# An edge and weight preparation stage with casts moved to ScalarE, a product emptied block by block, and no wait for the last store of the stage behind it

## The edit

In the first stage ScalarE casts the gathered destinations, codes and low parts; VectorE subtracts the first row of the windows in one operation with a broadcast operand and forms the code with two multiply-adds. The variance product comes before `Wv Wo`, whose four blocks are emptied and reduced to maxima as each is made. TensorE takes the one-column products and the maxima first, then the bias rows, then the code transposes, two pairs to a bank; ScalarE empties a bank with one copy, after the high parts of `Wv Wo` and `W1`. The low table lies in another region. Two x tiles are loaded and their moments taken in the first stage. In the second stage the moments come after the next normalisation, and the score matrix `Wq Wk^T` is split in four pieces inside the loop. Its stores are waited for by VectorE in the attention stage instead of at the end of the block. `moments` and `root_of_variance` hold the instructions of before.

```diff
+                sp.wait_ge(prep_found, 2)
+                for b in range(2):
+                    sp.dma_start(xin[b], x_t[b]).then_inc(norm_x[b], 16)
...
                 sp.wait_ge(prep_turned, NJ)
-                for b in range(XR):
+                for b in range(2, XR):
                     sp.dma_start(xin[b], x_t[b]).then_inc(norm_x[b], 16)
...
+                pe.wait_ge(weights_diag, 2)
+                pe.wait_ge(weights_out, K)
+                for k in range(K):
+                    ins = pe.matmul(ps[:, 0, k * P:(k + 1) * P], onesq, vardiag[:, k], start=True, stop=True)
+                ins.then_inc(weights_made, 1)
+
...
                     ins.then_inc(weights_made, 1)
 
-
                 pe.wait_ge(weights_diag, 1)
-                pe.wait_ge(weights_out, K)
-                for k in range(K):
-                    ins = pe.matmul(ps[:, 0, k * P:(k + 1) * P], onesq, vardiag[:, k], start=True, stop=True)
-                ins.then_inc(weights_made, 1)
-                pe.wait_ge(weights_rep, 1)
-                for i in range(K):
-                    ins = pe.matmul(ps[:, 1, :], rep[BK][:, i], wt[:, WQ, i, :], start=(i == 0), stop=(i == K - 1))
-                ins.then_inc(weights_made, 1)
-                for i in range(K):
-                    ins = pe.matmul(ps[:, 2, :], rep[BV][:, i], wraw[:, WO, i, :], start=(i == 0), stop=(i == K - 1))
-                ins.then_inc(weights_made, 1)
                 for b in range(K):
                     for i in range(K):
                         ins = pe.matmul(ps[:, 3, b:b + 1], wt[:, WK, i, b * P:(b + 1) * P], bcols[:, BQ, i:i + 1],
@@ -390,20 +421,29 @@
                     ins = pe.matmul(ps[:, 3, K:K + 1], rep[BQ][:, i], bcols[:, BK, i:i + 1],
                                     start=(i == 0), stop=(i == K - 1))
                 ins.then_inc(weights_made, 1)
...
-                pe.wait_ge(weights_out, K + 2)
-                pe.wait_ge(prep_coded, 1)
-                for j in range(NJ):
-                    if j >= 2:
-                        pe.wait_ge(prep_kept, j - 1)
-                    rows_of = slice(j * P // G, (j + 1) * P // G)
...
-                    pe.transpose(ps[:, j % 2, P:P + PW], t_low[:, rows_of].rearrange("p r e -> p (r e)"),
-                                 ident[0:PW, 0:PW]).then_inc(prep_turned, 1)
                 pe.wait_ge(weights_max, 1)
                 pe.transpose(ps[0:8, 7, 0:P], wide[:], ident[:]).then_inc(weights_all, 1)
                 pe.wait_ge(weights_max, 2)
                 pe.matmul(ps[:, 7, P:P + 8], onesq[0:8], maxima[0:8], start=True, stop=True).then_inc(weights_all, 1)
+                for i in range(K):
+                    ins = pe.matmul(ps[:, 1, :], rep[BK][:, i], wt[:, WQ, i, :], start=(i == 0), stop=(i == K - 1))
+                ins.then_inc(weights_made, 1)
+                for i in range(K):
+                    ins = pe.matmul(ps[:, 2, :], rep[BV][:, i], wraw[:, WO, i, :], start=(i == 0), stop=(i == K - 1))
+                ins.then_inc(weights_made, 1)
+
+                pe.wait_ge(weights_out, K + 2)
+                pe.wait_ge(prep_coded, 1)
+                pe.wait_ge(prep_cast, 3)
+                for j in range(NJ):
+                    pair, half_of = divmod(j, 2)
+                    if pair >= 2:
+                        pe.wait_ge(prep_kept, pair - 1)
+                    rows_of = slice(j * P // G, (j + 1) * P // G)
+                    at = half_of * 2 * P
+                    pe.transpose(ps[:, pair % 2, at:at + PW], t_code[:, rows_of].rearrange("p r e -> p (r e)"), ident[0:PW, 0:PW])
+                    pe.transpose(ps[:, pair % 2, at + P:at + P + PW], t_low[:, rows_of].rearrange("p r e -> p (r e)"),
+                                 ident[0:PW, 0:PW]).then_inc(prep_turned, 1)
...
-                for j in range(NJ):
-                    g, s = divmod(j, SPAN)
-                    act.wait_ge(prep_turned, j + 1)
...
+                act.wait_ge(prep_gathered, 16 * QW + 16)
+                act.copy(t_dst.bitcast(F32), t_dst).then_inc(prep_cast, 1)
+                act.wait_ge(prep_found, 3)
+                act.copy(t_code, t_code.bitcast(I32)).then_inc(prep_cast, 1)
+                act.wait_ge(prep_found, 4)
+                act.copy(t_low, t_src).then_inc(prep_cast, 1)
...
+                def keep_codes(pair):
+                    n = min(2, NJ - pair * 2)
+                    act.wait_ge(prep_turned, pair * 2 + n)
+                    act.copy(codelow[:, :, 0].rearrange("p v (w g) -> p g v w", g=QW)[:, pair * 2:pair * 2 + n],
+                             ps[:, pair % 2, 0:n * 2 * P].rearrange("p (g v n) -> p g v n", g=n, v=2)[:, :, :, 0:PW]
+                             ).then_inc(prep_kept, 1)
+
+                PAIRS = (NJ + 1) // 2
                 act.wait_ge(weights_scales, 1)
-                for parts, raw, s in ((w12parts, wraw[:, W1], S_W1), (mparts, mraw, S_M)):
-                    act.activation(parts[:, 0], raw, ACT.Copy, scale=c(s)).then_inc(weights_high, 1)
+                act.activation(wvoparts[:, 0], wvoraw, ACT.Copy, scale=c(S_WVO)).then_inc(weights_high, 1)
+                act.activation(w12parts[:, 0], wraw[:, W1], ACT.Copy, scale=c(S_W1)).then_inc(weights_high, 1)
+                for pair in range(PAIRS):
+                    keep_codes(pair)
...
+                dve.wait_ge(mixrows_loaded, 16 * 4)
+                dve.wait_ge(weights_made, K + 1)
+                link(dve.tensor_tensor(scale_row, mixrows[:, SCALE], ps[:, 0, :], ALU.mult))
+                link(dve.tensor_tensor(mixrows[:, BO], mixrows[:, BO], mixrows[:, MEAN], ALU.subtract))
+                link(dve.tensor_tensor(mixrows[:, BO], mixrows[:, BO], scale_row, ALU.mult))
+                dve.tensor_tensor(rows[:, MIXC], mixrows[:, BO], mixrows[:, BIAS], ALU.add)
+
+                def wvo_block(a):
+                    dve.wait_ge(weights_made, K + 2 + a)
+                    link(dve.tensor_tensor(wvoraw[:, a, :], ps[:, 4 + a, :], scale_row, ALU.mult))
+                    dve.tensor_reduce(mx[:, 0, a:a + 1], wvoraw[:, a, :], AX.X, ALU.max, apply_absolute_value=True)
+
+                wvo_block(0)
+                for t in range(2):
+                    moments(dve, t)
+                wvo_block(1)
...
                 dst_f = t_dst.bitcast(F32)
                 dve.wait_ge(prep_gathered, 16 * QW + 16)
-                link(dve.tensor_scalar(t_code.bitcast(I32), t_src, 7, None, ALU.logical_shift_right))
-                link(dve.tensor_scalar(t_src, t_src, P - 1, None, ALU.bitwise_and))
-                link(dve.tensor_copy(t_code, t_code.bitcast(I32)))
-                link(dve.tensor_copy(dst_f, t_dst))
-                for g in range(QW):
-                    js = slice(g * SUBS, (g + 1) * SUBS)
-                    ins = dve.tensor_scalar(dst_f[:, js], dst_f[:, js], thr[0:PW, g:g + 1], None, ALU.subtract)
-                link(ins)
-                link(dve.tensor_scalar(t_far, dst_f, 0.0, float(WIN - 1), ALU.max, ALU.min))
-                link(dve.scalar_tensor_tensor(out=t_code, in0=t_code, scalar=float(WIN), in1=dst_f,
-                                              op0=ALU.mult, op1=ALU.add))
-                link(dve.tensor_tensor(t_far, dst_f, t_far, ALU.subtract))
-                link(dve.scalar_tensor_tensor(out=t_code, in0=t_far, scalar=FAR, in1=t_code,
-                                              op0=ALU.mult, op1=ALU.add))
-                dve.tensor_copy(t_low, t_src).then_inc(prep_coded, 1)
-                dve.wait_ge(mixrows_loaded, 16 * 4)
...
-                dve.wait_ge(weights_made, 2 * K + 1)
-                link(dve.tensor_tensor(mixrows[:, SCALE], mixrows[:, SCALE], ps[:, 0, :], ALU.mult))
-                dve.wait_ge(weights_made, 2 * K + 2)
-                link(dve.tensor_copy(wqbkrow, ps[:, 1, :]))
-                dve.sem_inc(weights_out, 2)
-                link(dve.tensor_tensor(mixrows[:, BO], mixrows[:, BO], mixrows[:, MEAN], ALU.subtract))
-                link(dve.tensor_tensor(mixrows[:, BO], mixrows[:, BO], mixrows[:, SCALE], ALU.mult))
-                link(dve.tensor_tensor(rows[:, MIXC], mixrows[:, BO], mixrows[:, BIAS], ALU.add))
-                for a in range(K):
-                    ins = dve.tensor_tensor(wvoraw[:, a, :], ps[:, 4 + a, :], mixrows[:, SCALE], ALU.mult)
-                link(ins)
-                dve.wait_ge(weights_made, 2 * K + 3)
-                link(dve.tensor_tensor(bvorow, ps[:, 2, :], mixrows[:, SCALE], ALU.mult))
-                dve.wait_ge(weights_made, 2 * K + 4)
-                link(dve.tensor_copy(cg[:, 0, :], ps[:, 3, 0:K]))
-                link(dve.tensor_copy(c(BQBK), ps[:, 3, K:K + 1]))
...
+                dve.tensor_scalar(t_code.bitcast(I32), t_src, 7 - (WIN - 1), ~(WIN - 1), ALU.logical_shift_right, ALU.bitwise_and
+                                  ).then_inc(prep_found, 1)
+                wvo_block(2)
+                dve.wait_ge(prep_found, 3)
```

(131 more changed lines are left out.)

2 lines of the change are left out of this document (removed).

## The program it belongs to

```python
xn = layernorm(x)                                   # x is 3750 x 512, float32
# graph branch: two GCN convolutions over 123,750 edges (src, dst sorted by dst)
# attention branch
q, k, v = xn @ Wq + bq, xn @ Wk + bk, xn @ Wv + bv
att = softmax(q @ k.T)
out = v * (att / (1e-9 + att.sum(rows))).sum(columns)[:, None]
out = (out @ Wo + bo - bn_mean) * rsqrt(bn_var + 1e-5) * bn_scale + bn_bias
x = x + graph(xn) + relu(out) + xn
x = x + fp8_linear(layernorm(x))                    # scaled by the largest value
```

## Where the time went without the edit

| what | value |
|---|---|
| median of 3 runs | 1919.33 us |
| profiled execution, its own time | 1918.67 us |
| its span | 1916.9 us |
| TensorE busy over the span | 1834.0 us (96%) |
| VectorE busy over the span | 1359.4 us (71%) |
| 58.6 to 82.4 us: VectorE busy, TensorE busy, granted clock | 19.35 us, 12.04 us, 0.50 |
| 97.5 to 177.0 us (79.5 us): TensorE busy, VectorE busy, granted clock | 79.50 us, 70.77 us, 1.00 |

### Profiler output for the unedited kernel

One profiled execution on the slowest core, in us unless ns is written; L12 is line 12 of the kernel. 1 busy time (PEld: TensorE's weight loads), 2 busy tenths in 40 slices (PEclk: granted clock), 3 DMA queues, 4 the chain that ended last, 5 costly groups with the idle time before them and its releaser, 6 DMA issues. The chain is left out here.

```text
span 1916.9 us, 35068 instructions
## 1 busy us (share of the span) xinstructions
PE 1834.0 (96%) x11930; PEld 952.7 (50%) x11935; DVE 1359.4 (71%) x3614; ACT 806.7 (42%) x2133; POOL 576.3 (30%) x714
## 2 busy tenths in 40 slices
PE   7699999999999999999999999999999999999945
PEld 4455555555555555554544444444454444444422
DVE  5897899999999999997244333333333888778888
ACT  2334788888888888885211111111110000000037
POOL 4022455555555555561000000000001222222223
PEclk9699999999999999999899999999999999999979
DMA  7153011111111111111012111111112444443339
GB/s 253 44 173 114 23 43 46 51 51 44 42 43 43 43 42 43 43 43 65 19 65 64 64 67 67 66 62 62 62 62 90 144 140 140 146 148 128 136 46 131
DMA packets 57018, 151.40 MB, mean 79 GB/s; under 512 B 15809, under 2 KB 16065, under 8 KB 56882
## 3 DMA queue, kind: packets, MB, share of 16 engines
q1 hardware_dynamic: 35682, 110.41, 16.3%
q10 hardware_dynamic: 16416, 29.89, 4.9%
q0 software_dynamic: 4784, 9.34, 3.3%
HBM read 97.04 MB, written 52.58 MB: 78 GB/s over the span
## 5 line engine op out<-in xcount | busy, mean ns | idle before, releaser
L1039 PE MATMUL ps<-regionA,regionZ 128*128 128x512 f16 (+1 forms) x2880 | 607.9, 361 | 2.5 <-DVE regionZ L1541 1.9
L1387 POOL TENSOR_SCALAR regionB<-col,regionB 128x128 f16<-128x128 f16 x469 | 353.2, 764 | 270.2 <-PE ps L1049 255.5
L1039 PEld LDWEIGHTS ps<-regionA,regionZ 128*128 128x128 f16 x2880 | 257.9, 98 | 252.4 <-issue 1.6
L896 PE MATMUL ps<-regionA,regionZ 128*128 128x512 f16 x1682 | 370.3, 380 | 2.1 <-DVE regionZ L1766 2.1
L896 PE MATMUL ps<-regionB,regionZ 128*128 128x512 f16 x1682 | 367.8, 379 | 0.0
L896 PEld LDWEIGHTS ps<-regionA,regionZ 128*128 128x128 f16 x1682 | 164.8, 98 | 201.6 <-DVE regionZ L1766 2.6
L896 PEld LDWEIGHTS ps<-regionB,regionZ 128*128 128x128 f16 x1682 | 164.6, 98 | 192.4
L1520 DVE TENSOR_SCALAR regionB<-col,regionB 128x128 f16<-128x128 f16 x938 | 217.2, 272 | 0.0
L1690 DVE SCALAR_TENSOR_TENSOR regionZ<-ps,f_z,rows 128x512 f32<-128x512 f32 x30 | 22.5, 751 | 273.3 <-PE ps L910 264.2
L1256 ACT CAST regionB<-ps 128x240 f16<-128x240 f32 x469 | 166.9, 356 | 100.9 <-PE ps L1049 98.6
L1517 DVE TENSOR_TENSOR regionB<-col,regionB 128x240 f16<-128x240 f16 x469 | 197.4, 421 | 0.3 <-issue 0.3
(11 more groups left out here) (261 smaller groups left out, 2057.0 us busy)
## 6 DMA issues: line engine op xcount, KB each, us to landing
regionZ<-counts_dram SPq DMA_DIRECT2D x59, 960.0 KB, 4.7
counts_dram<-regionB SPq DMA_DIRECT2D x30, 928.0 KB, 3.7
regionZ<-in_x ACTq DMA_DIRECT2D x56, 256.0 KB, 2.7
mix_dram<-regionZ SPq DMA_DIRECT2D x30, 256.0 KB, 2.7
regionZ<-mix_dram ACTq DMA_DIRECT2D x30, 256.0 KB, 3.0
out<-regionZ ACTq DMA_DIRECT2D x28, 256.0 KB, 2.1
out<-regionZ POOLq DMA_DIRECT2D x28, 256.0 KB, 4.9
regionA<-in_W SPq DMA_DIRECT2D x3, 1024.0 KB, 14.2
```

Of the source, the lines that this page charges most:

```text
L896: ins = pe.matmul(ps[:, b, :], cbuf[:, b, i, :], y[:, i, h, :], start=(i == 0 and h == 0), stop=False)
L1039: ins = pe.matmul(ps[:, 2 + g % SB, 0:n], gparts[:, b, l, k, :], xparts[:, r, k, a:a + n], start=(k == 0 and l == 0 and r == 0), stop=(k = ...
L1387: ins = pool.tensor_scalar(lowhot[:, u % RING, q], col16[:, 0:P], column(low, t, u, q), None, ALU.is_equal)
```

## On the chip

The kernel now needs 0.59% less time.

The changed kernel takes 1907.40 us in the median of 4 runs (1905.48 to 1908.11), the kernel before 1918.59 us in 4 runs: a ratio of 0.9941 (95% interval 0.9924 to 0.9958), 11.2 us less. The profiled execution of the changed kernel is the fastest of the four (1905.48 us, span 1903.7 us), that of before took 1918.67 us (span 1916.9 us); so the two traces differ by 13.2 us, 2 us more than the medians.

The account below looks back on a forecast made before the run. VectorE's long chain set the first stage's end, with TensorE next. Gains of 7.9 us there, 1.5 us of moments and 1.7 us of store wait sum to 11 us: 1908.5 us, range 1904 to 1914.5 us.

Parts of the forecast that it names:

- the order across the engines in the first stage: First stage: VectorE has the maxima at about 56 us, its last low part at about 70; TensorE then becomes the end.
- some 5 us of casts and subtractions: First stage, VectorE's chain: the casts and the 15 small subtractions, folded into one, are taken from it, some 5 us.
- The stage's end: First stage: bias products end at about 67.5 us, code transposes take 6.5 us, stage ends at 74.5 instead of 82.4: 7.9 us.
- The start of the second stage: Second stage begins with two moments done, but the third x tile lands late: 1.5 us of 2.0 us are kept.
- The late third tile of x: Start of the second stage: the third x tile lands late, so 1.5 us of the 2.0 us of moments are kept.
- the middle of the next stage is bound by TensorE and should stay: Middle of the second stage: TensorE bounds it, so its time should stay unchanged.
- case for the other side: Bias products wholly at lower clock, 14 us; code transposes 10 us; four score-matrix pieces cost TensorE 1.3 us each: about 1923 us.
- The wait for the last store: End of the second stage: this wait goes, saving 1.7 us.

## Review

### Why the prediction was right

It forecast 1908.5 us, 11 us less, and 1907.40 us came, 11.2 us less. That the sum came so close is partly luck, since errors cancelled: in the traces the first stage gave 2.1 us more than forecast, the start of the second 0.5 us more, and the clock in the attention 1.5 us that nobody forecast, while the loop of the second stage took 2.4 us back.

- **Main cause: the order across the engines in the first stage.** The prediction said that the maxima would come early, that VectorE would stop being the end of the stage, and that TensorE's bias products and code transposes would be. So it is: the maxima came back at 55.01 us in place of 71.68 us, VectorE was done at 68.7 us, the copies of the code transposes at 71.93 us, and the second stage started at 72.40 us in place of 82.40 us. The number that shows the order to be the cause is that of a run in which only TensorE's order was undone, with the bias rows in front of the maxima and no engine given more work: the stage ended 8.1 us later and the kernel took 1913.98 us, which leaves 5.4 us of the 11.2 us. This is what TensorE's order is worth once VectorE comes to the maxima early. Alone it could not have brought that: before the change VectorE reached them at 69.4 us and then waited for TensorE 2.24 us only. That it now has them ready at 53.7 us is its own new order and shorter work: it does 7.4 us of rows, product blocks and moments from 35.5 to 42.9 us, where it had mostly waited for the edges, and the last two steps of the code come behind the maxima. Of these only the casts and the emptying by blocks were undone in runs of their own; how the rest shares the gain is not shown.
- **In the new order the casts taken off VectorE count for little.** The prediction listed some 5 us of casts and subtractions first. With the 3.5 us of casts put back on VectorE only 1.4 us came back at the end of the stage, and with `Wv Wo` emptied in one go instead of by blocks nothing came back (second stage at 72.20 us). In the new order VectorE waits for TensorE's products up to the maxima and has room behind them. How much the casts would have saved in the old order, where VectorE was the end, was not run, nor was the rest of the work taken off it (one subtraction in place of 15, one step of the code less).
- **The stage's end was put too late.** I gave it 7.9 us, it measured 10.0 us. I had the maxima at 56 us and the bias products' end at 67.5 us; they came at 55.0 and 64.6 us, since the products were back at the full clock sooner than I had assumed: they took 5.09 and 3.60 us. The code transposes went the other way: 7.45 us (64.48 to 71.93 us) against my 6.5 us, because the copies of full pairs came 0.90 us apart and not 0.8 us, and the first began 0.63 us after the first transpose. Copied one group at a time, the stage ended 1.5 us later.
- **The start of the second stage**: moments taken ahead of it were put at 1.5 us and measured 2.0 us (from the stage's start to its first product 4.4 us in place of 6.4 us). The late third tile of x did not cost what I had allowed for it. This reading rests on the two traces; no run took it apart.
- **The step that failed: "the middle of the next stage is bound by TensorE and should stay".** The loop gave back 2.35 us of a lead of 12.0 us. Two things were at work. With the moments moved behind the next normalisation, VectorE needs 3.07 us a tile without any wait, in place of 2.94 us, and so is slower than TensorE's 3.03 us; the prediction had no term for that. And each quarter of the score matrix's low part adds 0.52 us to a tile of VectorE; the first used up VectorE's lead, the other three put some 0.5 us each into TensorE's line (114.55 - 110.97 = 3.58 us for a tile of 3.03 us), and from then on VectorE set the tile at 3.07 us. With the low part split behind the loop again the 27 tiles took 81.96 us in place of 84.06 us, and the kernel 1905.08 us. The pieces in the old order of moments were not run; by estimate, 27 x 2.94 + 4 x 0.52 = 81.5 us, they would have fitted under TensorE's 81.7 us. Before the change that split had been hidden behind the last products, so moving it could gain nothing. The prediction had these pieces only in its case for the other side, at 1.3 us each; they belonged in the sum. (That case, by my reading of its terms, does not add up to the 1923 us that it names: bias products of 14 us in place of about 10.5 us, transposes of 10 us in place of 6.5 us and four pieces of 1.3 us take 12.2 us off the forecast gain, which gives about 1921 us.)
- **The wait for the last store** was put at 1.7 us and measured 1.74 us with the wait put back. The 1.5 us more in the two traces, from the granted clock in the first products of the attention, were not forecast, and they do not belong to the wait alone: one of six traces without it lost them too. Whether the wait makes that loss likelier stays open.

### What to carry to other kernels

When a stage ends on a chain over several engines, look first at what stands in front of the short step that all others wait for: with everything else of the change in place, two small TensorE operations moved ahead of 9 us of products were worth 8 us at the end of the stage, and 3.5 us of casts on VectorE 1.4 us. Look for room in an engine's waits and not in its busy share: 2.3 us of splitting were free behind a loop and cost 2.1 us inside it, because VectorE, busy for 93% of that loop before the change, had only 0.09 us a tile to spare, and the new order of its own instructions had taken that. And after each such move the end belongs to another engine, so price the chain that comes next, and not only the one removed.

### What the runs showed of the hardware

The granted clock fell while TensorE counted as wholly busy. In the changed kernel it ran one-column products from 48.13 to 53.0 us; the clock was 1.00 up to 52 us (TensorE busy 6.00 of 6.00 us) and 0.51 from 52.0 to 58.4 us. Before the change the same products ran from 54.91 to 61.3 us; the clock was 0.82 from 56 to 58 us, with TensorE busy 2.00 of 2.00 us, and stood at 0.50 from 58.6 us on. In the changed kernel it rose again under the wide bias products (0.50 from 56.12 to 58.4 us, 0.89 to 61 us, then 1.00).

Where it rises differs from trace to trace: the same first bias product, behind the same work of TensorE, took 5.09, 5.59 and 6.19 us in three traces. How much of the spread between runs of one kernel (2.6 us in the four runs of the changed one) comes from that is not shown: no kernel was traced twice, and from VectorE's first use of a product in the attention to the end the eight traces differ too (1724.3 to 1727.1 us). The Trainium skill, page "TensorE: Matmul & The Clock Gate", part 1 (the clock gate), says that the point of the change varies between runs of one kernel, since the monitor of TensorE's activity runs freely and is not reset when a kernel starts. These three traces, of three kernels alike up to that product, agree with it as far as they go.

The copies on ScalarE that scatter their words (each 15 words apart) cost more for each word than a plain one: 0.60 us for 128x256 and 1.05 us for 128x512, so 0.45 us for 256 more, while a plain 128x512 copy out of PSUM took 0.59 us. The groups of the single copies and of the copies in pairs (busy us, mean ns of one, idle before):

```profile
L468 ACT COPY regionB<-ps 128x256 f32<-128x256 f32 x15 | 8.0, 601 | 2.0 <-PE ps L443 1.5
```

```profile
L467 ACT COPY regionB<-ps 128x512 f32<-128x512 f32 x7 | 6.4, 1048 | 1.8 <-PE ps L445 1.8
```

So a copy of a pair is only 0.15 us shorter than two single ones; by the pace of copies that follow each other, which overlap a little in these records, it saves 0.22 us (0.91 in place of 1.13 us). The Trainium skill, page "ScalarE: Activation LUTs", section "What ACT_TABLE_LOAD costs", gives an activation with immediate scale and bias a fixed 186 ns and 0.833 ns for each element. By that page a cast of 128x1920 would be estimated at 1.79 us, and the trace agrees (1.79 us); for the scattered copies the traces show 1.75 ns for each further element, and the measurement decides.
